# Attention probabilities in a fused transformer kernel: the fetch buffer `rawT` is replaced by two arrival buffers inside `probT`, and the fetch is issued at another place

## The chip, the cores and the metric

The kernel runs on one core of one Trainium2 chip. The metric is the device time of one execution in microseconds. The engines are TensorE (PE, matmul), VectorE (DVE), ScalarE (ACT), GpSimd (POOL) and SyncE (SP), which here only issues DMAs. ScalarE issues DMAs too, in order with its other instructions.

## What is computed

Two residual layers over x (4 batches, 512 tokens, 512 features), all in float32. The first adds a block attention and a layer norm. The second is a transformer block with adaptive layer norm; its attention has 16 heads of 128:

```python
qkv = (x1 @ qkv_w + qkv_b).reshape(Bc, Tc, 3, H, DH)
q, k, v = (qkv[:, :, 0], qkv[:, :, 1], qkv[:, :, 2])
attn = jnp.einsum('bthd,bshd->bhts', q, k) * scale
attn = jax.nn.softmax(attn, axis=-1)
attn_out = jnp.einsum('bhts,bshd->bthd', attn, v).reshape(Bc, Tc, INNER)
attn_out = attn_out @ out_w + out_b
x = x + gate1 * attn_out
x2 = _ln(x) * (1.0 + scale2) + shift2
h = jax.nn.gelu(x2 @ ffn_w1 + ffn_b1, approximate=False)
x = x + gate2 * (h @ ffn_w2 + ffn_b2)
```

## The kernel before

**Split products.** Every large matmul operand is held as a high part (`HI`, rounded to float32r) and a low part (`LO`, the rest), and each product is three matmuls: high by high, high by low, low by high. ScalarE writes the high part of a result out of PSUM, VectorE the low part. They are "drains": L796 and L794 on ScalarE, L1000 and L998 on VectorE.

**Heads.** There are 64 heads n = 0 to 63 (4 groups of weights, 4 batches, 4 heads each), and `pe_order` writes TensorE's order out by hand. From head 4 on, step n is K(n), Q(n), D(n-4), S(n). K and Q are the projections, 12 matmuls each; S(n) makes the scores in four tiles, 12 matmuls; D(n-4) is the product of the probabilities and V for the head four earlier, 12 matmuls, and its result is O(n-4). After every fourth head (n = 7, 11, ..., 63) follows a "clump" of 96 matmuls: four tiles of V and four of the output projection Y. The MLP comes after the last head (H and Z products).

**The way of the probabilities of head n.** VectorE takes the maxima of S(n) (L1041), ScalarE the exponentials into `prob` (L846, two buffers), VectorE the reciprocals (L1046), GpSimd the normalisation (`normalise`, L696), VectorE transposes blocks of 32 in place (L1051). SyncE stores the head to HBM (`send_out`, L427, four DMAs of 256 KB, into one of three slots of `p_mid`). ScalarE's `bring_back` (L798 to L805) fetches it back transposed, four DMAs of 256 KB into the four tiles of `rawT`. ScalarE's `cut` (L855) copies each tile into the high part of `probT`. GpSimd's `low_part` (L699 to L702) subtracts the high part from `rawT` into the low part of `probT`. D(n) reads both parts of `probT`, tile by tile, behind the semaphore `c_lo`.

**Order on ScalarE.** Its program is the list of finished tiles (`DONE`) with the items of `ACT_EXTRA` put in behind named tiles (L131 to L134). `cut` of head n stands behind the drain of O(n-1), that is in step n+3, between D and the exponentials of head n+3. `back` of head n stands behind the exponentials of head n+2. Each of its DMAs waits until the low part of head n-1 has read the tile of `rawT` that it overwrites (L802, L803); the whole waits until head n is stored (L800). Every instruction of an engine waits behind the ones ahead of it; a DMA issue is one of them.

**Order on GpSimd.** In step n: the four low parts of head n-3, the four normalisations of head n, then a piece of the next weights to split (L632, L634), residual sums (L658, L667) and powers (L653).

**Order on SyncE.** `send_out(n-1)`, then `others(n)`: stores and loads of `xT`, weights into `raw`, gates, residual inputs (`load_x_back`). After the last head it waits for the last low part (L541) before `load_x_back(3)`, which uses `rawT` as its buffer (`x_back_buf`, L384 to L385). The hidden layer of the MLP (`hid`, L239) uses `probT` and V as buffers.

Of the kernel before, what the change touches and what calls it, by code (L numbers as in the profile page):

```python
# [6 lines left out]
F32R = mybir.dt.float32r  # L7
ACT = mybir.ActivationFunctionType
ALU = mybir.AluOpType
AX_X = mybir.AxisListType.X  # L10

P = 128
B = 4
S = 512
D = 512
KT = D // P
TT = S // P
H = 16
# [10 lines left out]
HI, LO = 0, 1  # L29
# [3 lines left out]
NH = G * SLOTS  # L33
LAG = 4
SLOTS_D = 3
# [7 lines left out]
def clump(n):  # L43

    return n % HG == HG - 1 and n > HG


def clump_tiles(n):
    g, b, _ = head(n)
    og, ob = (g, b - 1) if b else (g - 1, B - 1)  # L50
    return [("Y", og, ob, i) for i in range(TT)], [("V", g, b, j) for j in range(TT)]
# [69 lines left out]
AT = {t: n for n, t in enumerate(t for t in DONE if t[0] in M_KINDS)}  # L121
# [5 lines left out]
def put(extra, tile, *items):  # L127
    extra.setdefault(tile, []).extend(items)


ACT_EXTRA, DVE_EXTRA = {}, {}  # L131
for _n in range(NH):
    put(ACT_EXTRA, ("S", _n + 2, TT - 1) if _n + 2 < NH else ("H", 0, 2 * (_n - NH + 2) + 1), ("back", _n))
    put(ACT_EXTRA, ("Q", LAG - 1) if _n == 0 else ("O", _n - 1), *[("cut", _n, j) for j in range(TT)])  # L134
    _next = clump_tiles(_n)[1][:2] if clump(_n) else (("K", _n + 1), ("Q", _n + 1))
    put(DVE_EXTRA, ("S", _n, 2), ("inv", _n, 0))
    put(DVE_EXTRA, ("S", _n, 3), ("inv", _n, 1), ("inv", _n, 2))
    put(DVE_EXTRA, _next[0], ("inv", _n, 3), ("turn", _n, 0))
    put(DVE_EXTRA, clump_tiles(_n)[1][2] if _n in (7, 11) else _next[1],
        ("turn", _n, 1), ("turn", _n, 2), ("turn", _n, 3))  # L140
# [10 lines left out]
for _b in (2, 3):  # L151
    _n = HG * _b
# [13 lines left out]
def build(nc, x, cond, rms_w, Wk, Wo, gamma, beta, ada_w, ada_b, qkv_w, qkv_b, out_w, out_b,  # L166
          ffn_w1, ffn_b1, ffn_w2, ffn_b2, out):
    ctx = ExitStack()
    with ctx:
        def sb(name, shape, dt=F32, stack=ctx):  # L170
            return stack.enter_context(nc.sbuf_tensor(name, shape, dt))
# [10 lines left out]
        p_mid = nc.dram_tensor("p_mid", (SLOTS_D, S // SQ, SQ, TT, P), F32, kind="Internal").ap()  # L182
# [6 lines left out]
        raw = sb("raw", [P, 4, 512])  # L189
        prob = sb("prob", [P, 2, TT * S])  # L190
# [35 lines left out]
        proj_rows = Wk_sb[0:B, 0, :]  # L226
        att_sb = Wk_sb[:, 1, 0:KT * B]
        V = sb("V", [P, 2, TT, 512], F32R)
        probT = sb("probT", [P, 2, TT, S], F32R)
        later = ExitStack()  # L230
        O = sb("O", [P, 2, HG, S], F32R, stack=later)
        later.close()
        xx_in = sb("xx_in", [P, 2, TT, D])
        QK = sb("QK", [P, 2, 2, S], F32R)
        rawT = sb("rawT", [P, TT, S])
        hid0 = W[:, MK]
        cond_sb = proj[0:B, :]

        def hid(u):  # L239
            return hid0 if u == 0 else (probT, V)[u % 2]  # L240

        ps_s = ctx.enter_context(nc.psum_tensor("ps_s", [P, 4, 512], F32))
        ps_m = ctx.enter_context(nc.psum_tensor("ps_m", [P, 4, 512], F32))
# [3 lines left out]
        def f(ap):  # L247
            return ap.bitcast(F32)

        def prob_tile(n, t):  # L250

            return prob[:, n % 2].rearrange("p (s i c) -> p s i c", s=S // SQ, i=TT)[:, :, t, :]

        def by_block(ap):
            return ap.rearrange("p (s c) -> p s c", c=SQ)
# [75 lines left out]
        c_hi = sem("c_hi")  # L331
# [50 lines left out]
            return (x4 if b == 0 else raw)[:, i, :]  # L382

        def x_back_buf(b):  # L384
            return raw if b < 3 else rawT  # L385

        block = ctx.enter_context(nc.Block())

# [1 line left out]
        def _(sp):  # L390
# [147 lines left out]
            load_gate(3, 2)  # L538
            sp.wait_ge(raw_free, R_MLP + 2)
            load_x_back(2)  # L540
            sp.wait_ge(c_lo, TT * NH)  # L541
            load_x_back(3)
            store_xT(1, 1)
            init_acc(1, ffn_b2)
# [51 lines left out]
        def _(pool):  # L596
# [101 lines left out]

            def low_part(n, j):  # L699
                pool.wait_ge(c_hi, TT * n + j + 1)  # L700
                nc.gpsimd.tensor_tensor(probT[:, LO, j, :], rawT[:, j, :], f(probT[:, HI, j, :]),  # L701
                                        ALU.subtract).then_inc(c_lo, 1)  # L702

            def used(*tile):
                pool.wait_ge(m_done, AT[tile] + 1)
# [73 lines left out]
        def _(act):  # L779
# [18 lines left out]
            def bring_back(n):  # L798

                act.wait_ge(p_stored[n % 2], 16 * TT * (n // 2 + 1))  # L800
                for j in range(TT):
                    if n:  # L802
                        act.wait_ge(c_lo, TT * (n - 1) + j + 1)  # L803
                    act.dma_start(rawT[:, j, :], p_mid[n % SLOTS_D, TT * j:TT * j + TT].rearrange("s k q e -> (s k) (q e)")) \  # L804
                        .then_inc(p_loaded[j], 16)  # L805

            mods = [0]
# [10 lines left out]
            for tile in after(DONE, ACT_EXTRA):  # L818
                kind, n = tile[0], tile[1]
                if tile in HI_AT:  # L820
                    act.wait_ge(m_done, AT[tile] + 1)
                bank = ps_m[:, BANK[tile], :] if tile in AT else None
                if kind in "KQO":
                    g, _, h = head(n)
                    c = HG * g + h
                if kind == "X":
                    if tile == ("X", 0, 0, 0):
                        act.wait_ge(ada_cols_sb, 2)
                    modulate(*tile[1:], bank)
                elif kind == "K":  # L830
                    hi(QK[:, 1, HI, :], bank, cols[:, H + c:H + c + 1])
                elif kind == "Q":
                    hi(QK[:, 0, HI, :], bank, cols[:, c:c + 1])
                elif kind == "V":
                    hi(V[:, HI, tile[3], :], bank, None)
                elif kind == "O":
                    if n == 0:
                        act.wait_ge(ada_stored, 16)
                    hi(O[:, HI, h, :], bank, cols[:, 2 * H + c:2 * H + c + 1])
                elif kind == "S":  # L840
                    t = tile[2]
                    at = TT * n + t
                    act.wait_ge(max_done, at + 1)
                    if n > 1 and t == 0:
                        act.wait_ge(p_stored[n % 2], 16 * TT * (n // 2))
                    nc.scalar.activation(prob_tile(n, t), by_block(ps_s[:, t, :]), ACT.Exp, bias=neg_max[:, t:t + 1],  # L846
                                         accum_out=row_sum[:, t:t + 1]).then_inc(exp_done, 1)
                elif kind == "back":
                    bring_back(n)
                elif kind == "cut":  # L850
                    j = tile[2]
                    act.wait_ge(p_loaded[j], 16 * (n + 1))
                    if n and j == 0:
                        act.wait_ge(m_done, AT[("O", n - 1)] + 1)
                    nc.scalar.copy(probT[:, HI, j, :], rawT[:, j, :]).then_inc(c_hi, 1)  # L855
                elif kind == "H":
                    j = tile[2]
                    at = 4 * n + j
                    act.wait_ge(h_done, at + 1)
                    if n == 0 and j == 0:  # L860
                        act.wait_ge(p_stored[0], 16 * TT * NH // 2)
                    if at >= 4:
                        act.wait_ge(h_lo, at - 3)
                    nc.scalar.activation(x4[:, j, :], four[j], ACT.Gelu,  # L864
                                         bias=cols[:, 3 * H + 4 * (n // B) + j:3 * H + 4 * (n // B) + j + 1]) \
                        .then_inc(gelu_done, 1)
# [211 lines left out]
        def _(pe):  # L1078
# [101 lines left out]
            for s in ORDER:  # L1180
# [59 lines left out]
                elif kind == "D":  # L1240
                    j = s[2]
                    g, b, h = head(n)
                    if h == 0:
                        pe.wait_ge(m_free, AT[("V", g, b, j)] + 1)
                    pe.wait_ge(c_lo, TT * n + j + 1)
                    last = product(bank, lambda a, k: V[:, a, k, P * h:P * h + P],
                                   lambda c, k: probT[:, c, k, :], j, j + 1, TT)
                    if j == TT - 1:
                        last.then_inc(m_done, 1)
                elif kind == "H":  # L1250
# [49 lines left out]
```

## Time and profile before

| | |
|---|---|
| runs | 1561.11, 1556.91, 1555.99 us; median 1556.91 |
| profiled execution | 1553.57 us, its span 1551.8 us, mean clock of TensorE 0.987 |
| busy: PE, DVE, POOL, ACT | 95%, 57%, 50%, 37% of the span |
| chain that ended last | PE 71%, DVE 12%, POOL 5%, ACT 5%, DMA 4% |
| DMA | 273.31 MB, mean 176 GB/s |

A busy TensorE can still be slower than it could be, as its matmuls are pipelined and their ends are modelled. Two rows that overlap by up to 0.16 us belong to matmuls that follow each other without a pause. Idle time is printed in square brackets with the instruction that ended it. The time of an engine that TensorE doesn't wait for costs nothing.

### The profile page before, as it was taken

What the parts mean: (1) busy time and instruction counts of PE and PEld (TensorE: products, weight loads), DVE (VectorE), ACT (ScalarE), POOL (GpSimd) and SP (SyncE); (2) the same over time, 40 slices, a digit from 0 to 9 for tenths busy, and PEclk for the clock granted to TensorE, in tenths of its full rate; (3) what the DMA queues carried; (4) which work ended last, traced back from release to release, by engine and by line L of the source; (5) the groups of instructions that cost most, each with busy time, mean ns of one, the idle gap of its engine ahead of it and who ended that gap; (6) DMA issues with size and microseconds to landing.
All of it is one profiled execution on the core that took longest, in us unless ns stands there. A gap on an engine that the chain in (4) does not pass through costs nothing.

```text
span 1551.8 us, 17898 instructions
## 1 busy us (share of the span) xinstructions
PE 1478.9 (95%) x6414; PEld 1187.0 (76%) x6414; DVE 883.8 (57%) x1573; ACT 572.4 (37%) x1166; POOL 777.5 (50%) x803
## 2 busy tenths in 40 slices
PE   4798899999999999999999999999999899999998
PEld 2276677778788888888888887887877788888887
DVE  5668677664554645546464454667756744333355
ACT  1045435453453634436354353534633221111110
POOL 2845738277663738748364873845655504122000
PEclk9899999999999999999999999999999999999999
DMA  9346766685845757666485585859377466323343
GB/s 325 135 143 159 230 183 161 182 259 162 241 124 152 187 146 209 189 191 171 128 204 157 155 252 152 207 143 244 99 248 223 160 226 230 108 92 126 109 129 102
DMA packets 217992, 273.31 MB, mean 176 GB/s; under 512 B 12320, under 2 KB 143456, under 8 KB 214824
## 3 DMA queue, kind: packets, MB, share of 16 engines
q1 hardware_dynamic: 181040, 205.05, 47.7%
q10 hardware_dynamic: 36864, 67.13, 12.9%
q8 instruction: 51, 0.84, 0.2%
q14 instruction: 37, 0.30, 0.1%
HBM read 175.60 MB, written 96.53 MB: 175 GB/s over the span
## 4 chain that ended last, share of the span: by engine, by line
PE 71%; DVE 12%; POOL 5%; ACT 5%; DMA 4%; issue 2%; ACTq 1%; SPq 0%; DVEq 0%; POOLq 0%
PE ps_m L1162 52%; PE ps_s L1162 17%; DMA rawT<-p_mid 4%; POOL probT L701 3%; ACT prob L846 2%; DVE stats L936 2%; DVE prob L1051 1%; ACTq L804 1%; DVE acc L963 1%; DVE QK L1000 1%; DVE raw L884 1%; DVE raw L960 1%; ACT probT L855 1%; POOL W L634 1%; ACT QK L796 1%
## 5 line engine op out<-in xcount | busy, mean ns | idle before, releaser
L701 POOL TENSOR_TENSOR probT<-rawT,probT 128x512 fp32r<-128x512 f32 x256 | 327.9, 1310 | 311.5 <-ACT probT L855 309.7
L1162 PE MATMUL ps_m<-xT,W 128*128 128x512 f32 x1536 | 360.6, 390 | 0.6 <-DVE xT L998 0.6
L1162 PEld LDWEIGHTS ps_m<-xT,W 128*128 128x128 f32 x1536 | 288.8, 188 | 62.1 <-DVE xT L998 2.3
L696 POOL TENSOR_SCALAR prob<-prob,row_inv 128x512 f32<-128x512 f32 x256 | 176.2, 705 | 84.8 <-DVE row_inv L1046 83.7
L1162 PE MATMUL ps_s<-QK 128*128 128x512 f32 x768 | 192.6, 397 | 15.1 <-DVE QK L1000 14.9
L1000 DVE SCALAR_TENSOR_TENSOR QK<-ps_m,cols,QK 128x512 fp32r<-128x512 f32 x128 | 94.5, 739 | 191.6 <-ACT QK L796 191.4
L846 ACT ACTIVATE prob<-ps_s,neg_max 128x512 f32<-128x512 f32 x256 | 172.6, 688 | 56.5 <-DVE neg_max L1041 56.5
L796 ACT ACTIVATE QK<-ps_m,cols 128x512 fp32r<-128x512 f32 x128 | 85.5, 689 | 284.2 <-PE ps_m L1162 230.6
L1162 PE MATMUL ps_m<-probT,V 128*128 128x512 f32 x768 | 185.9, 390 | 1.4 <-POOL probT L701 1.4
L1162 PEld LDWEIGHTS ps_s<-QK 128*128 128x128 f32 x768 | 143.5, 190 | 54.2 <-DVE QK L1000 25.2
L1162 PE MATMUL ps_m<-W,O 128*128 128x512 f32 x768 | 179.6, 392 | 4.3 <-DVE V L998 4.3
L1162 PE MATMUL ps_m<-W,xT 128*128 128x512 f32 x768 | 177.4, 389 | 2.9 <-POOL W L634 2.9
L1162 PE MATMUL ps_s<-xT,W 128*128 128x512 f32 x768 | 176.7, 389 | 0.0
L1162 PEld LDWEIGHTS ps_m<-W,O 128*128 128x128 f32 x768 | 144.7, 189 | 35.7 <-DVE V L998 5.2
L1162 PEld LDWEIGHTS ps_m<-W,xT 128*128 128x128 f32 x768 | 143.9, 188 | 34.0 <-issue 4.1
L1162 PEld LDWEIGHTS ps_m<-probT,V 128*128 128x128 f32 x768 | 143.6, 188 | 32.9 <-POOL probT L701 3.1
L1051 DVE STREAM_TRANSPOSE prob<-prob 128x512 f32<-128x512 f32 x256 | 165.4, 684 | 4.7 <-POOL prob L696 4.6
L1162 PEld LDWEIGHTS ps_s<-xT,W 128*128 128x128 f32 x768 | 144.1, 188 | 29.9
L855 ACT CAST probT<-rawT 128x512 fp32r<-128x512 f32 x256 | 146.9, 619 | 46.9 <-DMA rawT<-p_mid 45.4
L1041 DVE TENSOR_REDUCE neg_max<-ps_s 128x1 f32<-128x512 f32 x256 | 162.7, 677 | 0.2
L864 ACT ACTIVATE prob<-ps_s,cols 128x512 f32<-128x512 f32 x64 | 44.0, 690 | 264.9 <-PE ps_s L1162 260.8
L632 POOL TENSOR_SCALAR W<-raw 128x512 fp32r<-128x512 f32 x96 | 65.6, 683 | 151.0 <-DMA raw<-in_L_cond_ffn_w 116.3
(135 smaller groups left out, 1329.7 us busy)
## 6 DMA issues: line engine op xcount, KB each, us to landing
p_mid<-prob SPq DMA_DIRECT2D x256, 256.0 KB, 4.8
rawT<-p_mid ACTq DMA_DIRECT2D x256, 256.0 KB, 5.4
xT<-xT_mid SPq DMA_DIRECT2D x96, 512.0 KB, 6.6
xT_mid<-xT SPq DMA_DIRECT2D x8, 2048.0 KB, 7.4
raw<-in_L_cond_qkv_w SPq DMA_DIRECT2D x12, 1024.0 KB, 6.0
raw<-in_L_cond_ffn_w SPq DMA_DIRECT2D x8, 1024.0 KB, 9.0
acc<-in_x SPq DMA_DIRECT2D x4, 1024.0 KB, 8.0
ada_raw<-in_L_cond_ada_w SPq DMA_DIRECT2D x4, 1024.0 KB, 10.5
```

What stands on the lines that cost most here:

```text
L632: nc.gpsimd.tensor_scalar(hi, src, 1.0, 1.0, ALU.mult, ALU.mult).then_inc(w_hi, 1)
L696: nc.gpsimd.tensor_scalar(prob_tile(n, t), prob_tile(n, t), row_inv[:, t:t + 1], 1.0, ALU.mult, ALU.mult).then_inc(norm_done, 1)
L701: nc.gpsimd.tensor_tensor(probT[:, LO, j, :], rawT[:, j, :], f(probT[:, HI, j, :]), ALU.subtract).then_inc(c_lo, 1)
L796: nc.scalar.activation(dst, bank, ACT.Identity, bias=bias).then_inc(hi_done, 1)
L846: nc.scalar.activation(prob_tile(n, t), by_block(ps_s[:, t, :]), ACT.Exp, bias=neg_max[:, t:t + 1], accum_out=row_sum[:, t:t + 1]).then_in ...
L855: nc.scalar.copy(probT[:, HI, j, :], rawT[:, j, :]).then_inc(c_hi, 1)
L864: nc.scalar.activation(x4[:, j, :], four[j], ACT.Gelu, bias=cols[:, 3 * H + 4 * (n // B) + j:3 * H + 4 * (n // B) + j + 1]) \
L936: link(v.bn_stats(stats[:, i, :], src))
L1000: v.scalar_tensor_tensor(out=dst, in0=bank, scalar=bias, in1=f(hi_part), op0=ALU.add, op1=ALU.subtract).then_inc(m_free, 1)
L1041: v.tensor_reduce(neg_max[:, t:t + 1], ps_s[:, t, :], axis=AX_X, op=ALU.max, negate=True).then_inc(max_done, 1)
L1051: v.transpose(prob_tile(n, t), prob_tile(n, t)).then_inc(turned, 1)
L1162: last = mm(out_ap, stationary(a, k), moving(c, k), start=(k == 0 and n == 0), stop=(k == last_k - 1 and n == len(PAIRS) - 1))
```

## The change

`rawT` is dropped, and `probT` gets a third part. Part 0 is the high part as before, parts 1 and 2 are arrival buffers, used in turn by odd and even heads (`arrival(n)` is 1 + n % 2). Head n is fetched into `probT[:, arrival(n)]`, `cut` copies from there into the high part, and `low_part` subtracts in place, so that the arrival buffer becomes the low part which D(n) reads. The total size stays. The buffer of head n is free when O(n-2) is done; `bring_back(n)` waits for that instead of the low part of head n-1. In ScalarE's order `back` of head n+1 now stands behind `cut` of head n (head 0 behind Q(2)). `load_x_back(3)` uses a buffer of `prob` and waits for the last store.

```diff
 for _n in range(NH):
-    put(ACT_EXTRA, ("S", _n + 2, TT - 1) if _n + 2 < NH else ("H", 0, 2 * (_n - NH + 2) + 1), ("back", _n))
+    if _n == 0:
+        put(ACT_EXTRA, ("Q", 2), ("back", 0))
     put(ACT_EXTRA, ("Q", LAG - 1) if _n == 0 else ("O", _n - 1), *[("cut", _n, j) for j in range(TT)])
+    if _n < NH - 1:
+        put(ACT_EXTRA, ("Q", LAG - 1) if _n == 0 else ("O", _n - 1), ("back", _n + 1))
...
-        probT = sb("probT", [P, 2, TT, S], F32R)
+        probT = sb("probT", [P, 3, TT, S], F32R)
...
-        rawT = sb("rawT", [P, TT, S])
...
-            return hid0 if u == 0 else (probT, V)[u % 2]
+            return hid0 if u == 0 else (probT[:, 0:2], V)[u % 2]
...
+        def arrival(n):
+
+            return 1 + n % 2
...
-            return raw if b < 3 else rawT
+            return raw if b < 3 else prob[:, (NH - 1) % 2].rearrange("p (i d) -> p i d", i=TT)
...
-            sp.wait_ge(c_lo, TT * NH)
+            sp.wait_ge(p_stored[(NH - 1) % 2], 16 * TT * NH // 2)
...
-                nc.gpsimd.tensor_tensor(probT[:, LO, j, :], rawT[:, j, :], f(probT[:, HI, j, :]),
-                                        ALU.subtract).then_inc(c_lo, 1)
+                low = probT[:, arrival(n), j, :]
+                nc.gpsimd.tensor_tensor(low, f(low), f(probT[:, HI, j, :]), ALU.subtract).then_inc(c_lo, 1)
...
                 act.wait_ge(p_stored[n % 2], 16 * TT * (n // 2 + 1))
+                if n > 1:
+                    act.wait_ge(m_done, AT[("O", n - 2)] + 1)
                 for j in range(TT):
-                    if n:
-                        act.wait_ge(c_lo, TT * (n - 1) + j + 1)
-                    act.dma_start(rawT[:, j, :], p_mid[n % SLOTS_D, TT * j:TT * j + TT].rearrange("s k q e -> (s k) (q e)")) \
+                    act.dma_start(f(probT[:, arrival(n), j, :]),
+                                  p_mid[n % SLOTS_D, TT * j:TT * j + TT].rearrange("s k q e -> (s k) (q e)")) \
                         .then_inc(p_loaded[j], 16)
...
-                    nc.scalar.copy(probT[:, HI, j, :], rawT[:, j, :]).then_inc(c_hi, 1)
+                    nc.scalar.copy(probT[:, HI, j, :], f(probT[:, arrival(n), j, :])).then_inc(c_hi, 1)
...
-                                   lambda c, k: probT[:, c, k, :], j, j + 1, TT)
+                                   lambda c, k: probT[:, arrival(n) if c else HI, k, :], j, j + 1, TT)
```

## Rows read from the trace of the kernel before

**Rows 1.** The page: TensorE's share, and the group of `cut`.
```profile
PE 1478.9 (95%) x6414; PEld 1187.0 (76%) x6414; DVE 883.8 (57%) x1573; ACT 572.4 (37%) x1166; POOL 777.5 (50%) x803
...
L855 ACT CAST probT<-rawT 128x512 fp32r<-128x512 f32 x256 | 146.9, 619 | 46.9 <-DMA rawT<-p_mid 45.4
```

**Rows 2.** Engines by stretch: stretch, its length, busy us of each, granted clock, DMA share, GB/s.
```profile
100.00:340.00 240.00, 217.20 (x932) 173.18 (x932) 172.86 (x326) 115.00 (x243) 136.08 (x139) 0.97 0.68 185
340.00:1030.00 690.00, 686.68 (x3023) 566.27 (x3022) 371.77 (x721) 310.02 (x660) 412.72 (x433) 1.00 0.66 178
1030.00:1160.00 130.00, 127.19 (x565) 104.00 (x565) 87.91 (x161) 62.44 (x133) 83.02 (x84) 1.00 0.67 188
```

**Rows 3.** Timeline of TensorE in two regular steps: start us, us, engine, line, what [idle].
```profile
570.50 5.60 PE L1162 MATMUL ps_m<-xT,W 128*128 128x512 f32 x24
...
581.38 5.60 PE L1162 MATMUL ps_m<-xT,W 128*128 128x512 f32 x24
```

**Rows 4.** The same for steps 4 to 7: their K products, S of step 6, the V products.
```profile
136.66 2.29 PE L1162 MATMUL ps_m<-xT,W 128*128 128x512 f32 x9
...
150.32 5.60 PE L1162 MATMUL ps_m<-xT,W 128*128 128x512 f32 x24
...
163.90 5.60 PE L1162 MATMUL ps_m<-xT,W 128*128 128x512 f32 x24
...
175.46 5.95 PE L1162 MATMUL ps_s<-QK 128*128 128x512 f32 x12 [2.51 <-DVE QK L1000]
181.21 5.71 PE L1162 MATMUL ps_m<-xT,W 128*128 128x512 f32 x24
...
193.07 11.04 PE L1162 MATMUL ps_m<-W,xT 128*128 128x512 f32 x48
```

**Rows 5.** Timeline of ScalarE in steps 4 and 5 and at `cut` of head 2.
```profile
145.06 1.27 ACT L796 ACTIVATE QK<-ps_m,cols 128x512 fp32r<-128x512 f32 x2 [2.42 <-issue]
...
158.64 1.27 ACT L796 ACTIVATE QK<-ps_m,cols 128x512 fp32r<-128x512 f32 x2 [3.05 <-PE ps_m L1162]
...
165.41 0.62 ACT L855 CAST probT<-rawT 128x512 fp32r<-128x512 f32 x1 [4.42 <-DMA rawT<-p_mid]
```

**Rows 6.** The fetch of head 0 by its line: durations in ns, minimum, median, maximum.
```profile
L804 ACTq DMA_DIRECT2D rawT<-p_mid x4: 344/448/453, 127.8 to 129.1; - x4
```

**Rows 7.** The chain that ended last, 640 to 671 us: start, us, what.
```profile
644.35 0.02 ACTq L845
...
644.73 2.17 ACT probT L855 x4
```

**Rows 8.** Timeline of ScalarE and SyncE's queue in a regular step.
```profile
579.45 2.17 ACT L855 CAST probT<-rawT 128x512 fp32r<-128x512 f32 x4
579.45 3.38 SPq L427 DMA_DIRECT2D p_mid<-prob  x4
...
583.52 0.70 ACT L846 ACTIVATE prob<-ps_s,neg_max 128x512 f32<-128x512 f32 x1
...
586.05 0.69 ACT L796 ACTIVATE QK<-ps_m,cols 128x512 fp32r<-128x512 f32 x1 [1.74 <-POOL probT L701]
```

**Rows 9.** The store of head 13 by its line, 326 to 332 us, and its landing.
```profile
L427 SPq DMA_DIRECT2D p_mid<-prob x4: 303/751/1429, 328.5 to 330.4; - x4
...
DMA to landing us min/median/max: 2.9/4.5/5.6
```

**Rows 10.** Timeline of ScalarE's queue in a crowded burst.
```profile
1126.06 3.21 ACTq L804 DMA_DIRECT2D rawT<-p_mid  x2
```

**Rows 11.** Timeline of TensorE at later stalls.
```profile
263.52 0.73 PE L1162 MATMUL ps_s<-QK 128*128 128x512 f32 x2 [1.92 <-DVE QK L1000]
...
337.25 3.24 PE L1162 MATMUL ps_s<-QK 128*128 128x512 f32 x12
...
669.50 11.16 PE L1162 MATMUL ps_m<-W,xT 128*128 128x512 f32 x48 [0.92 <-POOL W L634]
...
1062.70 0.73 PE L1162 MATMUL ps_s<-QK 128*128 128x512 f32 x2 [1.66 <-DVE QK L1000]
```

## The prediction

> **What bounds the kernel now.** I read the page first. TensorE is busy 95% of the span [rows 1], so only its idle time can be won, and I ask where that is. The table by stretches answers: 340 to 1030 us holds 3.3 us of idle time, 100 to 340 holds 22.8 and 1030 to 1160 holds 2.8 [rows 2]. The timeline of TensorE gives the yardstick. A regular step (K, Q, D, S: 48 matmuls) takes 10.88 us from start to start [rows 3], 0.227 us a matmul. Against it the waits of the other engines mean little: ScalarE's `cut` waits 45.4 us for the fetch of `rawT` [rows 1], but most of that lies inside steps in which TensorE never stops. So the sum counts only steps that last longer than 10.88 us, and asks of each what would have to come earlier.
>
> **The early steps.** The K products of heads 4 to 7 start at 136.66, 150.32, 163.90 and 181.21, and the V products behind head 7 at 193.07 [rows 4]. These four steps lose 2.78, 2.70, 6.43 and 0.98 us, 12.9 together. In each S starts late, released by VectorE's low half of K or Q, as in the S row of step 6 [rows 4]. VectorE waited for ScalarE's high half, and that stood behind the fetch: ScalarE issues four DMAs between the last exponential and K, and each may be issued only when the low part of the head before is done. Hence ScalarE comes to K at 145.06, idle 2.42 us for its own issues, and at 158.64, where the 3.05 us put down to TensorE are really two issues waiting on GpSimd [rows 5]. In step 6 `cut` waits for the landing as well (4.42 us for its second quarter alone) [rows 5]. S starts 2.51 us late, and its first twelve matmuls then take 5.95 us where 2.88 is usual [rows 4].
>
> **Part 1: `rawT` goes, two arrival buffers come.** Fetch n+1 no longer waits for low part n. The four waits on `c_lo` go, one wait on O(n-1) comes. Where it stands that product has just been waited for by `cut` and by its drain, so it costs nothing. Copies, subtractions and bytes keep their number and shape, and the tiles keep their sizes. The in-place subtraction I take at its present duration, at no cost. The bound is zero to 0.1 us on each of four, on a GpSimd that has idle time ahead of its low parts, so 0 to 0.4 us a step under cover.
>
> **Part 2: the four issues move.** They leave the place behind the exponentials of head n+3 and go behind the four `cut`s of head n, ahead of those exponentials. Queued behind them now: the exponentials, then the high halves of K and Q. So their price matters. An undisturbed burst, that of head 0, has issues of 0.344 to 0.453 us, about 1.8 us in all [rows 6]. Would the exponentials be 1.8 us later? I think not. In the chain of waits, the wait that stands ahead of the exponentials in the program (L845) is passed at 644.35, while the first `cut` begins at 644.73 and the four take 2.17 us [rows 7]. The sequencer had handed over all four before the first ran. I count from the start of the O drain, 0.6 us ahead of the copies. An issue in that place begins at about 0.2, the burst is over near 2.0, and the copies run until 2.8. The cover is about 0.8 us. It rests on loads that have landed. If they haven't, the sequencer stops at a `cut` and the issues come behind.
> Gone is the delay at the old place. In a regular step the copies begin at 579.45 and K is reached at 586.05 [rows 8]. The last exponential starts at 583.52 and takes 0.70 [rows 8], so K could be reached at about 584.2, up to 1.9 us earlier.
>
> **Part 3: the waits at the new place.** Fetch n+1 now asks about 4 us earlier that head n+1 be stored. The nearest case is head 13: its last quarter is issued at 330.4 and lands at most 5.6 us later, so by 336.0 [rows 9], 1.2 us before S of step 15 starts at 337.25 [rows 11]. In a regular step the store burst starts with the copies (579.45) and takes 3.38 us to issue [rows 8]. Its landing is asked for only one step later, 10.9 us on. So I charge nothing. If a store were later, the first 2.8 us would still lie under the copies.
> The store burst and the fetch burst now overlap on the two queues. A crowded burst shows the price: two issues took 3.21 us beside SP's large transfers [rows 10], against 0.9 alone. Bounds for a burst: 1.8 to 4.8 us, where the higher end would put the exponentials 2 us back. I take the low end, as the burst starts 0.4 us ahead of SP's and SP's first two issues are its short ones.
> The Trainium skill ("DMA: Bandwidth & Descriptors", section "Issuing engines are not separate DMA queues") says that DMAs started on different engines run on the same 16 DMA engines and interleave. By that rule the 1 MB of the fetch can delay the store that it now meets, and the trace bears the mechanism out in the crowded burst above. What it makes of the time is the second rival below.
>
> **Part 4: the end.** Fetches 62 and 63 go ahead of the GELUs, and `load_x_back(3)` waits for the last store and no longer for the last low part. I count 0.7 us for the low part of head 62, with bounds of 0 to 2.
>
> **The sum.** I walked the early steps through with these durations. Step 4 wins 2.4 us, since K is reached when the exponentials end and Q follows its product. Step 5 wins 2.7, step 6 wins 6.4, since fetch 2 goes out about 9 us earlier, ahead of the 2 MB store of `xT` that it runs into today. Steps 4 to 6 give 11.5 us. Step 7 and the clump behind it give back 1.4, since VectorE's affine and moment work then comes close to the step's length; 10.1 stay. Step 11 stalls 1.92 us [rows 11] and wins 1.0 of that, being held by VectorE too. Steps 14 and 15 lose 1.2 and win it all. Early part: 12.3 us.
> Middle: at heads 19, 35 and 51 V waits about 1 us for the last piece of its weights (0.92 at 669.50) [rows 11]. That piece stands on GpSimd behind the normalisation, which waits for K's drain. With K's drain over 1 us earlier all three go: 2.9 us. Small slips of S ahead of clumps add 1.2 us. Middle: 4.1, against 3.3 us idle plus small slips in the table.
> Steps 59 and 63: 1.66 us and 0.58 at the first [rows 11], 0.57 at the other, all behind issue bursts: 2.8 us.
> 12.3 + 4.1 + 2.8 + 0.7 = 19.9 us. The profiled execution took 1553.57 us (1.8 outside its span) and becomes 1533.7. The median of the three runs is 1556.91, 3.3 above it; from it the same sum gives 1537.
>
> **The rivals.**
> *First, VectorE takes over early.* It is busy 172.9 of the 240 us between 100 and 340 [rows 2], and it waits for GpSimd's normalisation in front of the low half of Q. For: in step 6 it has statistics and maxima to do before any exponential. Against: in the rows it is released by ScalarE, not late by itself. Steps 4 and 5 would win 5.1 and step 6 only its 3.1 us of slow matmuls or nothing. The sum falls by 4 to 9 us: 1541 to 1546.
> *Second, the stores come later* and ScalarE waits for them at the new place. Against: over 2.8 us of cover plus at least 1.2. For: 1 MB interleaved with the store, at the 180 GB/s or so of these stretches [rows 2], is 5.8 us if the store has to wait for all of it. That would overrun the 4.0 us by 1.8 at the nearest head and hardly anywhere else, as a regular step has over 5 in hand: 1538 to 1545 with some slack for waits that I don't see.
> *Third, slower: the burst isn't hidden.* The mechanism is the moved issues in front of the exponentials, stretched by SP's burst in the same moment. If a burst lasts to 6.7 us behind the O drain (4.8 long, starting late because the copies wait or the sequencer holds), K is reached at 9.4, and the low half of Q is ready about 1 us after S wants it. It decides from the point at which K is reached over 8.3 us behind the O drain; now it is 7.2. The price is 1 us on each of about 45 regular steps: +45 against the 12 to 17 that are still won, about 1587. For: the two bursts do coincide. Against: the passed wait [rows 7].
> *Fourth, the change gives nothing.* The fetch comes earlier but TensorE waits for other things in those steps. For: it never waits for `rawT` itself. Against: the chain of step 5. 1552 to 1561.
>
> **How the numbers follow.** Forecast 0.60, first rival 0.14, second 0.08, third 0.09, fourth 0.09. This kernel's measurement can tell about 0.3% (4.7 us) from no change. The forecast's own range is 1532 to 1544, from 13 to 25 us won: the early part may be 8 to 15, the rest 5 to 10. With the first two rivals nearly all up to 1547 is taken in, which is 0.82 of the chance; I set 1531 to 1549. The third rival stays outside. Faster by over 0.3%: forecast, first and second rival, 0.82. Within 0.3%: most of the fourth, 0.09. Slower: the third, 0.09.
>
> **What the changed profile would show.** Steps 4 to 6 start about 10.9 us apart; ScalarE's issues stand beside `cut`, not behind the exponentials; no idle time of ScalarE ahead of K is put down to the low part or to issuing; `cut` waits for its loads in a few places at most; V after head 35 starts with no wait. Wrong would be: exponentials later than 3 us behind the O drain, waits of S for the low half of Q in regular steps of the middle, ScalarE waiting for the stores, or VectorE at work without a pause between 165 and 200 us while S waits.

## The result and the profile after

| | before | after |
|---|---|---|
| median of four runs each (lowest to highest), us | 1556.45 (1555.35 to 1561.11) | 1535.93 (1534.51 to 1537.82) |
| profiled execution, us | 1553.57 | 1537.82 |
| its span, us | 1551.8 | 1536.1 |

The ratio is 0.9863, with an interval of 0.9839 to 0.9887: 20.5 us by the medians. The profiled execution of after is the slowest of its four, and that of before is below its median, so the two traces differ by 15.7 us only. What follows explains these 15.7; the medians say that a usual pair differs by some 5 more.

From the page of after: TensorE's share, four groups of instructions and the two DMA issues.

```profile
PE 1474.4 (96%) x6414; PEld 1189.9 (77%) x6414; DVE 895.2 (58%) x1573; ACT 566.7 (37%) x1166; POOL 775.3 (50%) x803
...
L708 POOL TENSOR_TENSOR probT<-probT 128x512 fp32r<-128x512 f32 x256 | 326.7, 1312 | 320.9 <-ACT probT L862 320.2
...
L1169 PE MATMUL ps_s<-QK 128*128 128x512 f32 x768 | 188.2, 393 | 6.9 <-DVE QK L1007 6.9
...
L862 ACT CAST probT<-probT 128x512 fp32r<-128x512 f32 x256 | 140.4, 623 | 3.5 <-DMA probT<-p_mid 3.4
...
p_mid<-prob SPq DMA_DIRECT2D x256, 256.0 KB, 5.5
```

The copies (L862) now wait 3.5 us for their fetches in the whole run, where it was 46.9 with 45.4 for the DMA [rows 1]. S waits 6.9 us for the low halves (14.9 in before). The subtraction in place takes 1312 ns. One of the four DMAs that store a head now takes 5.5 us to land at the median, where it took 4.8. That is the one figure here that points the other way, and it comes back below.

The table by stretches, to be read against [rows 2]:

```profile
100.00:340.00 240.00, 222.22 (x969) 180.34 (x968) 179.03 (x335) 119.34 (x256) 144.34 (x147) 0.98 0.68 194
340.00:1030.00 690.00, 690.00 (x3044) 570.90 (x3044) 385.80 (x728) 310.03 (x669) 416.32 (x438) 1.00 0.60 178
```

From 340 to 1030 us TensorE has no idle time left. Between 100 and 340 there remain 17.8 us.

**Where the gain arises.** I took the start of the same product in both timelines of TensorE and subtracted. A difference that grows is time won in between. In after, K of head 4, K of head 7 and V behind it start here (in before at 136.66, 181.21 and 193.07):

```profile
137.85 5.60 PE L1169 MATMUL ps_m<-xT,W 128*128 128x512 f32 x24
...
171.21 5.60 PE L1169 MATMUL ps_m<-xT,W 128*128 128x512 f32 x24
...
185.17 11.05 PE L1169 MATMUL ps_m<-W,xT 128*128 128x512 f32 x48
```

| up to | gained so far, us | in this part |
|---|---|---|
| K of head 4 | -1.2 | -1.2 |
| K of head 7 | 10.0 | +11.2 |
| first Y behind head 7 | 7.4 | -2.6 |
| V behind head 11, and its clump (K of head 12) | 9.0 | +1.6 |
| V behind head 15 | 8.7 | -0.3 |
| V behind head 51 (1.1, 1.1 and 1.9 of it at heads 19, 35 and 51) | 13.4 | +4.7 |
| last Y (head 63) | 17.5 | +4.1 |
| first Z | 18.3 | +0.8 |
| H of the third sequence, and the end | 15.8, 15.7 | -2.6 |

**A regular step** of ScalarE in after, from the O drain on. ACTq is its sequencer issuing DMAs:

```profile
579.71 0.69 ACT L802 ACTIVATE O<-ps_m,cols 128x512 fp32r<-128x512 f32 x1 [2.03 <-PE ps_m L1169]
579.92 0.81 ACTq L810 DMA_DIRECT2D probT<-p_mid  x2
580.30 0.61 ACT L862 CAST probT<-probT 128x512 fp32r<-128x512 f32 x1
...
581.25 1.10 ACTq L810 DMA_DIRECT2D probT<-p_mid  x1
581.33 1.14 ACT L862 CAST probT<-probT 128x512 fp32r<-128x512 f32 x2
582.45 0.69 ACT L853 ACTIVATE prob<-ps_s,neg_max 128x512 f32<-128x512 f32 x1
...
585.15 0.69 ACT L802 ACTIVATE QK<-ps_m,cols 128x512 fp32r<-128x512 f32 x1
```

The issues stand behind the copies in the program and yet begin ahead of the first of them, 0.21 us behind the start of the O drain. To stand behind the copies thus means to wait until the sequencer has handed them over, not until they have run. The issues are over at 582.35, and the exponentials follow the copies with no gap. K is reached 5.4 us behind the O drain.

**A crowded step.** ScalarE where heads 3 and 4 are fetched:

```profile
157.30 1.60 ACTq L810 DMA_DIRECT2D probT<-p_mid  x2
157.68 1.66 ACT L862 CAST probT<-probT 128x512 fp32r<-128x512 f32 x3
158.94 2.65 ACTq L810 DMA_DIRECT2D probT<-p_mid  x1
...
161.62 1.57 ACTq L810 DMA_DIRECT2D probT<-p_mid  x1
163.29 0.69 ACT L853 ACTIVATE prob<-ps_s,neg_max 128x512 f32<-128x512 f32 x1 [3.43 <-issue]
...
174.14 2.98 ACTq L810 DMA_DIRECT2D probT<-p_mid  x4
177.22 0.69 ACT L853 ACTIVATE prob<-ps_s,neg_max 128x512 f32<-128x512 f32 x1 [4.84 <-PE ps_m L1169]
```

The burst lasts from 157.30 to 163.19, beside SyncE's store of head 4. ScalarE sits idle for 3.43 us ahead of the exponentials. One step on, the fetch is issued only at 174.14. The chain of waits says for what:

```profile
159.22 6.29 SPq L433
...
165.55 8.57 DMA p_mid<-prob
```

The store of head 4 took SyncE until 165.5 to issue and 8.57 us more to land, and ScalarE stood at the moved wait. Its four DMAs took 8.6 to 13.6 us each from issue to landing; in before the same four had taken 6.9 to 9.3, already the slow case. The Trainium skill ("DMA: Bandwidth & Descriptors", section "Issuing engines are not separate DMA queues") has transfers of several issuers interleave on the same engines; the 8.57 us, against a median of 5.5, agree. SyncE had issued the 2 MB store of `xT` before it:

```profile
152.00 1.42 SPq L399 DMA_DIRECT2D xT_mid<-xT  x1
```

A load of 1 MB (a bias into `acc`) followed it at 153.52. What TensorE sees of it, and of the third crowded step:

```profile
181.42 0.73 PE L1169 MATMUL ps_s<-QK 128*128 128x512 f32 x2 [1.90 <-DVE QK L1007]
...
198.63 5.74 PE L1169 MATMUL ps_m<-W,O 128*128 128x512 f32 x24 [2.41 <-DVE V L1005]
...
317.09 0.73 PE L1169 MATMUL ps_s<-QK 128*128 128x512 f32 x2 [1.01 <-DVE QK L1007]
```

### The profile page after: what moved, and what is told of

Its sections match the earlier page's. It is cut to its first block, busy times and chain, and to the rows that moved or that the text cites. A ratio compares the mean times of both kernels' runs of the same rounds, so it can differ in the third digit from the quotient of the medians.

```text
span 1536.1 us, 17897 instructions
## 1 busy us (share of the span) xinstructions
PE 1474.4 (96%) x6414; PEld 1189.9 (77%) x6414; DVE 895.2 (58%) x1573; ACT 566.7 (37%) x1166; POOL 775.3 (50%) x803
## 3 DMA queue, kind: packets, MB, share of 16 engines
q10 hardware_dynamic: 36864, 67.13, 13.4%
## 4 chain that ended last, share of the span: by engine, by line
PE 80%; DVE 10%; ACT 3%; DMA 2%; POOL 2%; ACTq 1%; issue 1%; SPq 1%; DVEq 0%; POOLq 0%
PE ps_m L1169 59%; PE ps_s L1169 19%; ACT prob L853 2%; DVE stats L943 1%; DVE prob L1058 1%; DVE acc L970 1%; DVE raw L891 1%; ACTq L810 1%; DMA probT<-p_mid 1%; DVE raw L967 1%; PE ps_m L1177 1%; POOL probT L708 1%; DVE QK L1007 1%; DMA p_mid<-prob 1%; DMA raw<-x_mid 1%
## 5 line engine op out<-in xcount | busy, mean ns | idle before, releaser
L708 POOL TENSOR_TENSOR probT<-probT 128x512 fp32r<-128x512 f32 x256 | 326.7, 1312 | 320.9 <-ACT probT L862 320.2
L1169 PE MATMUL ps_s<-QK 128*128 128x512 f32 x768 | 188.2, 393 | 6.9 <-DVE QK L1007 6.9
L1058 DVE STREAM_TRANSPOSE prob<-prob 128x512 f32<-128x512 f32 x256 | 166.3, 687 | 18.3 <-POOL prob L702 17.4
L862 ACT CAST probT<-probT 128x512 fp32r<-128x512 f32 x256 | 140.4, 623 | 3.5 <-DMA probT<-p_mid 3.4
```

What stands on the lines that cost most here:

```text
L708: nc.gpsimd.tensor_tensor(low, f(low), f(probT[:, HI, j, :]), ALU.subtract).then_inc(c_lo, 1)
L862: nc.scalar.copy(probT[:, HI, j, :], f(probT[:, arrival(n), j, :])).then_inc(c_hi, 1)
L1058: v.transpose(prob_tile(n, t), prob_tile(n, t)).then_inc(turned, 1)
L1169: last = mm(out_ap, stationary(a, k), moving(c, k), start=(k == 0 and n == 0), stop=(k == last_k - 1 and n == len(PAIRS) - 1))
```

## Experiments

Each ratio is against the kernel before on the same chip. My theory at the start was the prediction's: both halves of the change work, the lost wait for the subtraction and the earlier place, and the burst at the new place is free. The rivals: the place does it all; or only the length of the burst counts.

**1. The old place, with two buffers.** The issues go back to where they were, the waits on `c_lo` stay away.

```diff
-    if _n < NH - 1:
-        put(ACT_EXTRA, ..., ("back", _n + 1))
+    put(ACT_EXTRA, ("S", _n + 2, TT - 1) if ... , ("back", _n))
```

> Two arrival buffers, but the four issues stay behind the exponentials of head n+2 as in the kernel before; no wait on the low parts. This is the second buffer alone. My theory (both halves of the change matter: the burst itself holds ScalarE for 1.2 to 1.8 us ahead of K, and the wait on the low part adds to it): step 4 keeps its stall, as only the burst was in front of K there; step 5 loses its wait on GpSimd; the V stalls of about 1 us at heads 19, 35 and 51 shrink to about 0.4; some 8 to 10 us of the 20 are won, so 1546 to 1549. Rival A (the buffer does it all): 1536, as the changed kernel. Rival B (the place does it all): 1556, as before.

Measured: 1555.3 us, ratio 0.9997 (0.9988 to 1.0007). My 1546 to 1549 was wrong: the second buffer and the lost waits alone are worth nothing. The timeline of ScalarE shows what came in their place:

```profile
395.38 0.33 ACTq L807 DMA_DIRECT2D probT<-p_mid  x1
...
395.74 1.18 ACTq L807 DMA_DIRECT2D probT<-p_mid  x1
396.94 1.64 ACTq L807 DMA_DIRECT2D probT<-p_mid  x2
398.63 1.27 ACT L799 ACTIVATE QK<-ps_m,cols 128x512 fp32r<-128x512 f32 x2 [2.12 <-PE ps_m L1166]
```

The burst takes 3.2 us by itself with no wait in it, and K stands behind it. The waits for the subtraction had only stood in front of that price. The table of waits has K drains waiting for issues:

```profile
ACT QK L799 <- issue: 39.7, 25, 2.6
```

In before it was 21.5 us in 12 places, and 32.0 us in 22 places were put down to the subtraction. The drains' whole idle time is the same, 284.2 us in before and 284.1 here.

**2. The new place, with the wait for the subtraction.** The other half alone, as far as it can be had: fetch n+1 behind the copies of head n, but only when the subtraction n is done, as one buffer would ask.

```diff
                 for j in range(TT):
+                    if n:
+                        act.wait_ge(c_lo, TT * (n - 1) + j + 1)
                     act.dma_start(f(probT[:, arrival(n), j, :]), ...
```

> The changed kernel, and each issue of head n+1 waits again for the low part of head n, as one buffer would need it: the place alone. The low parts end about 6.4 us behind the O drain, so the exponentials begin at about 6.5 and K is reached at about 9.2. That is beyond the 8.3 us that the prediction took for the point from which S waits for the low half of Q. My theory: 0.5 to 1 us lost on each of about 45 regular steps, 1565 to 1595. Rival (ScalarE has room in hand in the regular steps, K at 9.2 is early enough): only the early steps lose, 1536 to 1548.

Measured: 1624.32 us, ratio 1.0438 (1.0422 to 1.0453). The direction was expected, the size was not: S waited 51.0 us for the low halves, in 62 places. The timeline of ScalarE:

```profile
594.68 3.99 ACTq L812 DMA_DIRECT2D probT<-p_mid  x4
598.78 0.69 ACT L855 ACTIVATE prob<-ps_s,neg_max 128x512 f32<-128x512 f32 x1 [4.02 <-POOL probT L708]
```

So the place needs the second buffer, and the buffer is worth nothing without the place. Neither half has a gain of its own.

**3. A longer burst.** Eight issues of 128 KB instead of four of 256 KB.

```diff
-                    act.dma_start(f(probT[:, arrival(n), j, :]), ...
+                    for half in range(2):
+                        at = slice(S // 2 * half, S // 2 * half + S // 2)
+                        act.dma_start(f(probT[:, arrival(n), j, at]), ...
```

> The changed kernel with the fetch of a head in eight issues of 128 KB, not four of 256 KB: twice the burst at the new place, same bytes. My theory (the burst runs under the copies, and behind them there is about 1 us in hand until K is too late): a burst of 3.6 to 5 us delays the exponentials by 1 to 2.4 us, regular steps of the middle stay at 10.88 us; only the crowded steps 5 to 11 lose more; 1537 to 1545. Rival (the burst is not hidden and each microsecond of it is lost on each head): 1.8 us on 45 steps, 1600 or more.

Measured: 1585.49 us, ratio 1.0188 (1.0164 to 1.0212). My theory fell here, and the prediction's third rival came true at twice the issues. ScalarE, then TensorE:

```profile
522.56 4.94 ACTq L812 DMA_DIRECT2D probT<-p_mid  x4
527.60 0.69 ACT L855 ACTIVATE prob<-ps_s,neg_max 128x512 f32<-128x512 f32 x1 [4.90 <-issue]
...
530.27 1.28 ACT L802 ACTIVATE QK<-ps_m,cols 128x512 fp32r<-128x512 f32 x2
...
531.80 0.73 PE L1171 MATMUL ps_s<-QK 128*128 128x512 f32 x2 [1.02 <-DVE QK L1009]
```

The burst began at 520.15 beside SyncE's store and lasts 7.35 us (my 3.6 to 5 was too short), K is reached 10.3 behind the O drain (519.94), beyond the 8.3 of the prediction, and S stands 1.02 us plus 0.58 a moment later. In the next step SyncE's store comes later, the burst takes 3.7 us and nothing is lost. So only some of the steps pay.

**4. The store of `xT` later.** In the changed kernel, the second sequence's `xT` is stored at head 7 instead of head 4. The 1 MB load into `acc` behind it moves too, so what follows is the price of both, 3 MB in all.

```diff
-                if n in (4, 8, 12):
+                if n in (7, 8, 12):
                     first_use(n // HG)
```

> The changed kernel; SyncE's store of the second batch of xT (2 MB) and the load of the bias into acc (1 MB) go out behind the store of head 6, ahead of the clump, not behind that of head 3. My theory: in the changed kernel they hold up the fetch of head 3 (its burst takes 6 us) and the store of head 4 (landed at 174.1 us), for which ScalarE then waits at the new place; that costs most of the 3.6 us that the early steps fell short of the forecast. Without it the fetch burst of head 3 takes under 3 us, no wait for the store of head 4, S of step 7 starts less than 1 us late: 2 to 4 us faster than the changed kernel, 1532 to 1534. Rival (VectorE's work of the first stage sets these steps): S of step 7 is as late as before, 1536.

Measured: 1532.13 us, ratio 0.9846 (0.9829 to 0.9862). ScalarE in the two steps shown above:

```profile
160.49 0.69 ACT L853 ACTIVATE prob<-ps_s,neg_max 128x512 f32<-128x512 f32 x1 [1.63 <-DVE neg_max L1048]
...
167.20 0.81 ACTq L810 DMA_DIRECT2D probT<-p_mid  x2
```

The fetch of head 4 is issued at 167.20 instead of 174.14, with no wait for a store. K of heads 4 to 7 start exactly 10.88 us apart, and V behind head 7 comes 4.4 us earlier than in after (1.0 of it won before K of head 4).

**5. The same edit on the kernel before.**

> The kernel before with one edit: the store of the second sequence's xT and the load behind it are issued at head 7 instead of head 4. Question: is the 3.8 us that this edit won in the changed kernel a price of the new place of the fetches (store of head 4 late, so ScalarE stands at the moved wait), or a price that both kernels paid? Theory A (shared traffic price: in the kernel before the cuts of steps 5 and 6 stand 3 to 4 us for a fetch that queued behind the same 2 MB): 1551 to 1554, a gain of 2 to 4 us, at the K starts of steps 5 and 6. Theory B (the price belongs to the new place alone): within 1.5 us of 1556. By A most of the change's own 20 us stays with the better order of transfers; by B it would be 24 of which 4 are owed to the new place.

Measured: 1550.87 us, ratio 0.9972 (0.9955 to 0.9989). Theory A holds: this traffic beside the early heads cost the old kernel about as much, as a late fetch there, as a late store here. K of heads 6 and 7 in this run:

```profile
162.75 5.60 PE L1162 MATMUL ps_m<-xT,W 128*128 128x512 f32 x24
...
174.35 5.60 PE L1162 MATMUL ps_m<-xT,W 128*128 128x512 f32 x24
```

Step 6 takes 11.60 us, where it took 17.31 in before and takes 11.60 in after. Both edits win the same 5.7 us there. So what the change wins in step 6 comes from its fetch going out ahead of this traffic, and experiment 10, at the old place, will show the loss again. Step 7 gives back 3.1 us here, and 2.1 in after.

**6. A shorter burst.** Two issues of 512 KB a head, at the new place.

```diff
-                for j in range(TT):
-                    act.dma_start(f(probT[:, arrival(n), j, :]), ...
+                for j in range(0, TT, 2):
+                    act.dma_start(f(probT[:, arrival(n), j:j + 2, :]), ...
```

> The changed kernel, with each head fetched by two issues of 512 KB instead of four of 256 KB; place, buffers and waits as they are. If the number of issues in a burst is the price that shows at the crowded steps (burst of head 3: 6 us, of heads 7 and 10: 4 to 5), the burst falls to about half everywhere (regular step 2.5 us to about 1.3, crowded 6 to about 3) and 1 to 4 us are won, most of it before 330 us: 1532 to 1535. Rival: only the bytes and the queue behind them count, and the first cut has to wait for a transfer twice as long: no burst gets shorter as a whole, 1536 to 1540.

Measured: 1532.17 us, ratio 0.9857 (0.9841 to 0.9874). (Two copies wait for one landing each time.) The gain lies where it was expected, 4.4 us by K of head 15. The interval overlaps that of the changed kernel, so the timelines carry this verdict rather than the medians.

**7. The burst without its cover.** The fetch of head n+1 is issued just ahead of the copies of head n. Only the fetch of head 1 stays where it was, and odd and even heads get landing semaphores of their own.

```diff
+    if 0 < _n < NH - 1:
+        put(ACT_EXTRA, ("O", _n - 1), ("back", _n + 1))
     put(ACT_EXTRA, ..., *[("cut", _n, j) for j in range(TT)])
-    if _n < NH - 1:
-        put(ACT_EXTRA, ..., ("back", _n + 1))
```

> The changed kernel, with the fetch of head n+1 issued just ahead of the four copies of head n instead of just behind them (the same drain before both; the landing semaphores are split by parity of the head). It takes away the cover of the burst. Prediction's step: the burst is free because ScalarE's sequencer works through it while the copies still run. If so, copies and exponentials now come 2 to 2.5 us later in every step; the K drain, reached 5.4 us behind the start of the O drain in the changed kernel, is reached 7.4 to 7.9 behind it, still under the 8.3 from which a step gets longer; so regular steps lose nothing, crowded ones (burst of 4 us and more) lose 1 to 3 each: 1538 to 1548. Rival A (the burst was never hidden, its cost is in the changed kernel already): 1536 within 1 us, with copies no later. Rival B (the point lies lower than 8.3, as in the run with eight issues, or the copies become late for the O product through the subtractions): 0.5 to 1 us lost in each of some 45 steps, 1560 to 1580.

Measured: 1556.63 us, ratio 1.0008 (0.999 to 1.0026). The whole gain is gone, though the fetches go out as early as in the changed kernel and wait for no subtraction. My range of 1538 to 1548 was too low, and rival A is out. A regular step, and then a crowded one, of ScalarE:

```profile
572.75 2.15 ACTq L812 DMA_DIRECT2D probT<-p_mid  x4
575.00 2.18 ACT L864 CAST probT<-probT 128x512 fp32r<-128x512 f32 x4 [1.62 <-issue]
...
579.75 0.70 ACT L804 ACTIVATE QK<-ps_m,cols 128x512 fp32r<-128x512 f32 x1
...
631.96 2.19 ACT L864 CAST probT<-probT 128x512 fp32r<-128x512 f32 x4 [4.18 <-issue]
```

and TensorE right behind the second:

```profile
637.75 0.96 PE L1171 MATMUL ps_m<-probT,V 128*128 128x512 f32 x3 [0.27 <-POOL probT L710]
...
639.81 2.35 PE L1171 MATMUL ps_s<-QK 128*128 128x512 f32 x9 [0.63 <-DVE QK L1009]
```

The copies wait 1.62 us for the issues, K is reached 7.1 behind the O drain, and the regular step still lasts 10.88, as the point of 8.3 has it. But where SyncE is at work too the copies wait 4.18 us. Then GpSimd's subtraction is late for the D product, a path that I had not priced, and S behind it as well; V behind heads 19, 35 and 51 waits for its weights again, 1.47, 1.08 and 1.31 us. The cover is worth about 20 us, as much as the change.

**8. Both edits together.**

> Both edits together on the changed kernel: two issues of 512 KB a head, and the store of the second sequence's xT at head 7. If they work on different stalls: 1532 less the gain of the two issues, 1528 to 1531. If both take away the same stall of steps 5 and 6 (the long burst of head 3): 1532 within 1.5 us, no better than the later store alone.

Measured: 1529.58 us, ratio 0.9838 (0.9822 to 0.9855), the lowest median of the study. Against the later store alone it is 2.6 us by the medians; the profiled spans differ by 0.3 only (1528.3 and 1528.0), for 1.3 us won by K of head 15 are lost again behind it.

**9. One issue a head**, with the later store.

> The changed kernel with each head fetched by one issue of 1 MB (instead of four of 256 KB), and the store of the second sequence's xT at head 7. With two issues and the same store 1529.6 was measured, with four 1532.1. Theory: what is left to win is the burst at crowded steps, and most of it went with the first halving; but now all four copies of a head wait for the whole MB: a fetch landed within 5 us and is used a step (10.9 us) later, so the wait shows only where it is crowded: 1528 to 1531. Rival: the copies of steps 5, 6, 10 and 11 wait for the whole MB, 1 to 3 us each: 1531 to 1537.

Measured: 1531.93 us, ratio 0.9834 (0.9818 to 0.985), not to be told from two issues; the median lies 0.9 us above my range and in the rival's. From the table of waits:

```profile
ACT probT L861 <- DMA probT<-p_mid: 5.3, 4, 3.1
```

The copies now wait 5.3 us for the whole megabyte. With two issues and the same store it was 2.1. A burst shorter than that of two issues buys nothing more here.

**10. Two issues at the old place.**

> Fetches at the old place (ahead of the exponentials' last K and Q drains), two arrival buffers, no waits for subtractions, as in the run of the old place with four issues (1555.3), but with two issues of 512 KB a head. Question: is the price of the old place the length of the burst that stands in front of a drain? If yes, halving the number halves what is lost against the new place with two issues (1532.2): 1540 to 1546. Rival: at the old place the transfers themselves are late or collide (the loads of xT and the store of a head run then), whatever the number of issues: 1551 to 1557.

Measured: 1543.21 us, ratio 0.99 (0.988 to 0.992). Against experiment 1 the halved burst alone gives 12 to 15 us (medians and ratios), so most of what the old place costs is the length of the burst in front of K. Against experiment 6 some 7 to 11 us remain, and 5.8 of them arise in one place, between K and S of head 6. ScalarE at the copies of head 2:

```profile
164.21 1.15 ACT L859 CAST probT<-probT 128x512 fp32r<-128x512 f32 x2 [5.82 <-DMA probT<-p_mid]
...
169.75 1.14 ACT L859 CAST probT<-probT 128x512 fp32r<-128x512 f32 x2 [4.40 <-DMA probT<-p_mid]
```

Fetch 2, issued at 153.77, runs into the 2 MB store; from the new place it goes out at 146.4, ahead of it.

**11. The last load held back.** The one edit of the end undone:

```diff
             sp.wait_ge(p_stored[(NH - 1) % 2], 16 * TT * NH // 2)
+            sp.wait_ge(c_lo, TT * NH)
             load_x_back(3)
```

> The changed kernel with one thing undone at the end: the last load of x that goes back for the residual waits again for the last subtraction of the attention, as before. The prediction gave this part of the change 0.7 us (0 to 2). In the changed kernel the load is issued at 1166.96 and the last subtraction ends at 1168.40, so the wait can move the load by 1.5 us at most, and what is behind it on SyncE's queue (the store of xT, the bias rows) as much. Theory: nobody waits for that load within 10 us, the part is worth nothing: 1535.9 within 1 us. Rival: the prediction's 0.7 to 2 us: 1536.6 to 1538.

Measured: 1534.57 us, ratio 0.9848 (0.983 to 0.9867). This part of the change gives nothing. Whether it costs something can't be said, the intervals overlap.

**12. The changed kernel again.**

> The changed kernel itself once more, in more rounds, since the variants built on it differ from it by 1 to 6 us and its own ratio is known to 0.24% only. Question: are the later store (0.9846), two issues (0.9857), both (0.9838) and the last load held back (0.9848) really better than it, or is part of that the spread between chips and hours? If the stalls seen in its profile at steps 5 to 7 are a fixed part of it: 1535 to 1537, ratio 0.9855 to 0.9870, K products of heads 6 and 7 and V behind head 7 within 0.5 us of the profile shown, apart from what the clock does to S of head 3. If they came by chance in one execution: 1531 to 1533, ratio about 0.984.

Measured: 1536.7 us, ratio 0.9865 (0.9843 to 0.9886). K of head 7 and V behind it start at 170.48 and 185.60, against 171.21 and 185.17 in after: the stalls of steps 6 and 7 are a fixed part of the kernel. So experiments 4, 8 and 9 are better than it by some 0.2 to 0.3% of the time (0.9846, 0.9838 and 0.9834 against 0.9865). The intervals of the ratios overlap, as the kernel before spreads most, but the highest of their executions (1533.13) lies below the lowest of the changed kernel's eight (1534.06).

## Why the prediction came out as it did

The time, 1537, was met within 1.1 us, and the mechanism of the forecast was the one at work. But several terms of the sum were off, with both signs, and that they cancel is luck.

**Part 1, at no cost:** right. The subtraction takes 1312 ns in place. But Part 1 is also worth nothing by itself (experiment 1), where I had let "two issues waiting on GpSimd" carry part of step 5.

**Part 2, the burst is hidden under the copies:** right in regular steps, and the step that everything hung on. It starts 0.21 us behind the O drain as reckoned (0.2), ends 2.6 behind it instead of 2.0, and the copies run until 2.76. In crowded steps it is not hidden: the exponentials wait 17.7 us for issues in after, in 10 places. Experiment 7 shows that without this cover nothing is won, experiment 3 that with a burst of 7.35 us the third rival's mechanism is real. The point was put at 8.3 us. The runs bracket it: a step at 7.1 loses nothing (experiment 7), step 6 of after, with K reached at 8.9, loses 0.72.

**Steps 4 to 6:** 11.2 won against 11.5 said. **Step 7 and the clump** give back 2.6 instead of 1.4 (2.1 of it in step 7). **Step 11** wins 1.6 instead of 1.0, the 0.3 us at K of head 11 counted with it. **Steps 14 and 15** were to win 1.2 and lose 0.3; in before they lose 1.85 us against two regular steps, not the 1.2 of the sum (K of head 14 at 316.71, V behind head 15 at 340.32). And 1.2 us were lost before K of head 4, where the change does nothing. Early part: 8.7 against 12.3.

The step that failed is Part 3, "so I charge nothing". Its nearest case was looked for at head 13, in the trace of before, but the store of head 4 is the one that came late: the fetch burst and SyncE's burst now overlap, and the 2 MB were issued ahead of both. It is the second rival, in one place. Removing that traffic gives 3.4 us at V behind head 7 (experiment 4), more than the 1.2 by which the clump missed. Also failed: the low end taken for every burst. Beside a store it lasts up to 5.9 us (fetch 3), above the bound of 4.8, and step 6 is 0.72 us over its 10.88. In step 14 the burst lasts 3.4 us only, but it begins 4.2 behind the O drain, as the copies wait for their loads; K is reached 10.3 behind it and the step loses 2.1 us. Two issues win back 2.0 of the 4.4 us of experiment 6 in that step alone.

The first rival, VectorE, did not take over in steps 4 to 6. With the later store ScalarE's exponentials wait 1.63 us for `neg_max` there while TensorE runs on. In the clump behind head 7 VectorE does hold TensorE: the first Y waits for its low half of V, 1.89 us in before, 2.41 in after, and still 2.40 in experiment 4.

**Middle:** 4.7 against 4.1. The three V products lost their waits as said. **Steps 59 and 63:** 4.1 against 2.8; K and V behind them had small slips besides the named stalls.

**End:** 0.7 forecast. First Z stands 0.8 better, though experiment 11 gives the load's changed wait no share in it; then 2.6 us go. The timeline of TensorE:

```profile
1164.25 7.09 PE L1169 MATMUL ps_m<-W 128*128 128x512 f32 x24 [1.50 <-DVE xT L1005]
...
1208.87 8.57 PE L1169 MATMUL ps_m<-W,V 128*128 128x512 f32 x24 [1.85 <-DVE xT L1005]
```

The same matmuls behind the same waits took 5.74 and 7.25 us in before; the first of them:

```profile
1182.59 5.74 PE L1162 MATMUL ps_m<-W 128*128 128x512 f32 x24 [1.50 <-DVE xT L998]
```

The granted clock over 1158 to 1172 is 0.88, and over the like stretch of before 1.00. So in this pair 2.7 us went with the clock. It is no price of the change: with the fetches at their old place these 24 matmuls took 8.54 us in experiment 1. Whether the order costs something here as well stays open. From the last Y to H of the third sequence it took 98.4 us in before and 100.1 in after, in experiments 11 and 12 98.1 and 101.9. And in experiment 12, the same kernel as after, the D products wait for the subtraction there:

```profile
1155.55 3.95 PE L1169 MATMUL ps_m<-probT,V 128*128 128x512 f32 x9 [2.40 <-POOL probT L708]
```

The 1.2 us ahead of K of head 4 are of the same kind: behind a wait of 4.8 us in both, S of head 3 took

```profile
133.84 4.17 PE L1169 MATMUL ps_s<-QK 128*128 128x512 f32 x12
```

and 3.01 us in before (granted clock from 134 to 138 us 0.71 and 1.00). In experiment 5, without the change, it took 4.26. These two places, 3.9 us, are most of why the profiled pair shows 15.7 where the sum said 19.9 and the medians say 20.5.

## What to carry over

DMA issues on a compute engine's queue have a length, here 1.8 us for four when undisturbed and up to 5.9 when SyncE issues at the same time, and whatever stands behind them pays it. Put them behind instructions whose operands are already there, in as few issues as the landing allows, and free the buffer early enough that they can go there. A wait that looks like the cause may only hide such a price: remove it alone, and see, before a change is built around it.

## What the runs showed of the hardware

One fetch issue took 0.33 to 0.45 us alone and up to 2.65 us while SyncE's queue issued too. Splitting a head's 1 MB into eight issues made 7.35 us of burst beside SyncE's store, where four took 2.4 beside it, more than in proportion; eight without a store beside them took 3.7. ScalarE's sequencer passed four queued copies and began issuing while none had run, 0.38 us before the first. The Trainium skill ("Advanced Engine Details and Errata", section "Engine Queue Depths") gives ScalarE 8 entries on trn2; four copies handed over at once agree with that. And equal stalls of TensorE were followed by 24 matmuls in 5.74 us in one execution and 7.09 in another.
